# A decoder layer on 8 cores: how the feed-forward activations are turned and split into two fp16 parts

## The chip, the cores and the metric

One Trainium2 chip, all 8 of its cores, each with its own engines: TensorE (PE, its weight loads shown apart as PEld), VectorE (DVE), ScalarE (ACT), GpSimd (POOL) and SyncE (SP), which issues the transfers. The cores work on different parts of the batch and do not talk to each other. The metric is the device time of the slowest core in microseconds. Before the change three runs gave 495.77, 496.62 and 512.71 us, median 496.62.

## The reference, cut to what matters

The layer is self-attention with a time bias, cross-attention to a context, and a gated feed-forward block with block-wise 4-bit rounding of both operands of each product; a layer norm follows each of the three. The input is 128 x 128 x 256 in fp32. The part that the change touches is the product of the rounded `h` with the rounded down weights:

```python
def fp4_quant_dequant(x):
    xb = x.reshape(shape[:-1] + (shape[-1] // BLOCK, BLOCK))     # blocks of 16
    scale = jnp.max(jnp.abs(xb), axis=-1, keepdims=True) / 6.0
    idx = jnp.searchsorted(_MID, jnp.abs(xb / scale))
    q = _GRID[idx] * jnp.sign(xn) * scale
def fp4_linear(x, w):
    return jnp.einsum('bsk,nk->bsn', fp4_quant_dequant(x), fp4_quant_dequant(w))
gate = fp4_linear(x, w_gate)         # 256 -> 704
y = fp4_linear(x, w_up)
h = jax.nn.silu(gate) * y            # 704 wide
return fp4_linear(h, w_down)         # 704 -> 256
```

## The kernel before, in words

Each core works on 16 tiles of 128 tokens. A first loop (lines 405 to 467 for TensorE) does the self-attention of one tile per pass and prepares the weights beside it; it ends some 200 us into the span. A second loop, which the change touches, is a software pipeline of 20 steps `r`. In each step five tiles are in five stages: NORM1 (tile `o`), SCORES (`sc`), CONTEXT (`cx`), GATE (`ga`) and DOWN (`dn`), each one tile behind the stage before. Steps 4 to 15 have all five stages; the last four steps lose one stage each from the front. There is no planner: each engine's order of work is the order in which its own program is written, and an engine that waits on a semaphore holds up everything that stands behind it in its own program. PSUM is eight banks: `scores` (four banks) and `work` (four banks, called `bank[0]` to `bank[3]`).

Products with fp32 inputs are made as three products of fp16 parts: high x high, high x low, low x high (`PARTS`). So `h`, once rounded, has to be brought into a turned form (the 704 columns, padded to 768 = 6 x 128, on the partitions) and into a high and a low fp16 part. Before the change it goes like this, for tile `dn` of step r:

- At the end of step r-1 GpSimd finishes the rounding: `dequantise` for each half of 352 columns takes the rounding constant off (`tg`, line 870) and multiplies by the block's scale (`hq`, line 872). Between the two halves it works on the norm of the tile that leaves (`rsqrt_var`, `shift_of_mean`, lines 848 to 855).
- In step r ScalarE copies each half of `hq` to fp16 (`high_of_h`, line 720, into `hq16`), one copy ahead of the tanh of the first half of the gate, one behind the tanh of the second.
- GpSimd subtracts that from `hq` (`low_of_h`, line 879), both halves at the very start of its step, ahead of the variances of the other two norms.
- TensorE, behind the last product of the gate (line 483), waits for both halves (`hq0`, `hq1`), makes 12 fp16 transposes (line 359), six of the high part into `bank[0]` and six of the low part into `bank[1]`, and only then `first_scores(1)` (line 313), the second half of the score maxima's product, which VectorE waits for.
- ScalarE copies each turned part, 768 fp16 columns, to `hqt16` (line 783). TensorE makes 18 products with the down weights (line 492): 12 with the high part, and, after the scores of the step, 6 with the low part.

In the last two steps VectorE does the rounding's last operations itself (`take_off`, `scale_h`), and in the step before the last both `low_of_h`. In these two steps TensorE also makes 26 and 22 products whose results nobody reads (`stay_warm`, line 398).

## Time and profile before

| | |
|---|---|
| median of 3 runs | 496.62 us (495.77 to 512.71) |
| the profiled execution's own time | 494.8 us |
| its span, slowest core (7) | 493.3 us (the cores: 487.4 to 493.3) |
| busy, PE / DVE / ACT / POOL | 406.3 / 382.7 / 304.0 / 181.1 us |
| one full step of the second loop | 17.3 us |

The span is the time from the first to the last instruction of one core. A busy share is an average over stages with different limits. All rows shown are of core 7. The second loop runs from about 200 us to the end; a full step in it is the distance between two records of the same instruction, for example from 300.38 to 317.67 us for the first transpose of `h`.

### The profile page before, as it was taken

What the parts mean: (1) busy time and instruction counts of PE and PEld (TensorE: products, weight loads), DVE (VectorE), ACT (ScalarE), POOL (GpSimd) and SP (SyncE); (2) the same over time, 40 slices, a digit from 0 to 9 for tenths busy, and PEclk for the clock granted to TensorE, in tenths of its full rate; (3) what the DMA queues carried; (4) which work ended last, traced back from release to release, by engine and by line L of the source; (5) the groups of instructions that cost most, each with busy time, mean ns of one, the idle gap of its engine ahead of it and who ended that gap; (6) DMA issues with size and microseconds to landing.
All of it is one profiled execution on the core that took longest, in us unless ns stands there. A gap on an engine that the chain in (4) does not pass through costs nothing.

```text
span 493.3 us, 17300 instructions; the slowest of 8 cores (487.4 to 493.3 us)
## 1 busy us (share of the span) xinstructions
PE 406.3 (82%) x5876; PEld 293.1 (59%) x5876; DVE 382.7 (78%) x972; ACT 304.0 (62%) x595; POOL 181.1 (37%) x303
## 2 busy tenths in 40 slices
PE   1599888888979876879988888898888889778884
PEld 1466666665757754656666665666556566555452
DVE  3789898989644343489989988998898899888772
ACT  2377878687966566555675576567557657654132
POOL 1023232323012332015446534644653563355321
PEclk9789999999989999799999999999999999998889
DMA  7932121211442210010011011011101100000000
GB/s 205 297 124 24 14 24 16 23 13 20 62 138 25 35 44 23 2 24 23 3 33 25 12 35 33 3 35 34 22 15 34 35 3 12 13 12 2 12 11 23
DMA packets 42325, 19.00 MB, mean 39 GB/s; under 512 B 34048, under 2 KB 40192, under 8 KB 42112
## 3 DMA queue, kind: packets, MB, share of 16 engines
q1 hardware_dynamic: 42240, 17.90, 15.9%
q8 instruction: 49, 0.80, 0.7%
q14 instruction: 36, 0.29, 0.2%
HBM read 13.70 MB, written 4.19 MB: 36 GB/s over the span
## 4 chain that ended last, share of the span: by engine, by line
DVE 34%; issue 23%; PE 23%; POOL 10%; ACT 5%; DMA 2%; DVEq 2%; POOLq 1%; ACTq 0%; SPq 0%
DVE mx L970 8%; POOL hq L879 4%; PE work L284 3%; PE scores L483 3%; DVE tg L1099 2%; POOL tg L870 2%; PE work L359 2%; PE work L398 2%; PE work L300 2%; DVE xn_c L1099 2%; DMA xt_a<-xt 2%; PE work L347 2%; DVE q L946 2%; PE work L492 1%; POOL rstd_f L849 1%
## 5 line engine op out<-in xcount | busy, mean ns | idle before, releaser
L970 DVE TENSOR_REDUCE mx<-scores 128x8 bf16<-128x1024 f32 x64 | 76.8, 1224 | 7.6 <-PE scores L313 7.6
L611 ACT ACTIVATE e<-scores 128x1024 f32<-128x1024 f32 x64 | 62.4, 1035 | 7.3 <-PE scores L330 7.1
L483 PE MATMUL scores<-wgu,xqt 128*128 128x352 f16 x384 | 66.2, 316 | 0.0
L870 POOL TENSOR_TENSOR tg<-tg,hm 128x352 f32<-128x352 f32 x30 | 31.4, 1046 | 78.0 <-DVE tg L1112 78.0
L483 PEld LDWEIGHTS scores<-wgu,xqt 128*128 128x128 f16 x384 | 36.8, 99 | 19.7 <-issue 0.4
L492 PE MATMUL work<-wdn,hqt 128*128 128x256 f16 x288 | 39.5, 289 | 7.6 <-ACT hqt L783 7.6
L783 ACT ACTIVATE hqt<-work 128x768 f16<-128x768 f16 x32 | 24.2, 808 | 32.0 <-PE work L359 32.0
L636 ACT ACTIVATE scores<-bias_kq 128x1024 f32<-128x1024 f32 x32 | 32.8, 1024 | 17.7 <-DVE mx L970 17.6
L601 ACT ACTIVATE q<-work,qk_scale 128x256 f16<-128x256 f32 x96 | 40.5, 482 | 3.3 <-PE work L284 2.7
L347 PE MATMUL work<-e,v 128*32 128x128 f32 x1024 | 37.1, 285 | 4.2 <-issue 2.8
L840 POOL TENSOR_TENSOR wnorm<-wnorm,wmagic 128x384 f32<-128x384 f32 x12 | 11.9, 996 | 72.8 <-DVE wnorm L1041 72.8
L492 PEld LDWEIGHTS work<-wdn,hqt 128*128 128x128 f16 x288 | 27.4, 102 | 16.9 <-issue 12.8
L720 ACT ACTIVATE hq<-hq 128x352 f16<-128x352 f32 x32 | 15.9, 497 | 32.1 <-POOL hq L872 28.1
L347 PEld LDWEIGHTS work<-e,v 128*32 128x32 f32 x1024 | 27.4, 113 | 9.6 <-issue 7.0
L284 PE MATMUL work<-xt_a,wself 128*128 128x128 f16 x384 | 32.3, 236 | 0.0
L732 ACT ACTIVATE xqt<-scores 128x256 f16<-128x256 f32 x32 | 12.5, 391 | 24.6 <-PE scores L366 18.9
L284 PEld LDWEIGHTS work<-xt_a,wself 128*128 128x128 f16 x384 | 27.6, 107 | 0.0
L879 POOL TENSOR_TENSOR hq<-hq 128x352 f16<-128x352 f32 x30 | 25.6, 852 | 2.2 <-ACT hq L720 1.7
L872 POOL TENSOR_TENSOR hq<-tg,hs 128x352 f32<-128x352 f32 x30 | 23.6, 785 | 6.3 <-POOL tg L870 6.0
L359 PE MATMUL work<-ident,hq 128*128 128x128 f16 x192 | 13.3, 218 | 14.2 <-POOL hq L879 14.2
L353 PE MATMUL work<-small_sb,ct 128*128 128x128 f32 x128 | 20.4, 283 | 3.1 <-ACT ct L751 3.0
L946 DVE SCALAR_TENSOR_TENSOR q<-work,qk_scale,q 128x256 f16<-128x256 f32 x32 | 13.9, 477 | 11.4 <-ACT k L606 11.4
(163 smaller groups left out, 1029.3 us busy)
## 6 DMA issues: line engine op xcount, KB each, us to landing
wraw<-w_ffn SPq DMA_DIRECT2D x3, 768.0 KB, 16.4
xt_a<-xt SPq DMA_DIRECT2D x4, 512.0 KB, 15.6
x_o<-x SPq DMA_DIRECT2D x16, 128.0 KB, 3.0
ctx_dram<-ctx SPq DMA_DIRECT2D x16, 128.0 KB, 3.4
wraw<-ctxt SPq DMA_DIRECT2D x4, 512.0 KB, 8.8
att<-ctx_dram SPq DMA_DIRECT2D x16, 128.0 KB, 3.3
out<-y_sb SPq DMA_DIRECT2D x16, 128.0 KB, 1.8
wself<-w_self SPq DMA_DIRECT2D x2, 512.0 KB, 8.6
```

What stands on the lines that cost most here:

```text
L284: ins = pe.matmul(to[:, cols], w[:, w_part, c // KC, kc, (c % KC) * P:(c % KC + 1) * P], src[:, x_part, kc, :], start=(not biased and kc = ...
L347: ins = pe.matmul(to[c0:c0 + ROWS, (h // 4) * P:(h // 4 + 1) * P], a.v[:, side, h, :], a.e[:, g, idx, :], start=True, stop=True)
L483: ins = pe.matmul(scores[:, 2 * half + kind, 0:HALF], xqt16[:, x_part, c, :], wgu[:, w_part, c, at:at + HALF], start=(x_part + w_part + c ...
L492: ins = pe.matmul(bank[0][:, 0:D], hqt16[:, h_part, c * P:(c + 1) * P], wdn[:, w_part, c, :], start=(n == 0 and c == 0), stop=(n == len(PA ...
L601: ins = act.activation(flat(a.q[:, side, part, m, :, :]), src[:, 0:KC * P], ACT.Copy, scale=qk_scale[:, m:m + 1])
L611: act.activation(t.e[:, 2 * pair:2 * pair + 2, :, :].rearrange("p g h n -> p (g h n)"), scores[:, 2 * pair:2 * pair + 2, :].rearrange("p g ...
L636: return act.activation(scores[:, 2 * pair:2 * pair + 2, :].rearrange("p g (h n) -> p (g h) n", n=P), table[:, :].unsqueeze(1).broadcast_t ...
L783: act.activation(hqt16[:, part, :], bank[part].bitcast(F16)[:, 0:IP], ACT.Copy)\
L870: link(pool.tensor_tensor(tg[:, half, :], tg[:, half, :], hm[:, half, :], ALU.subtract))
L879: pool.tensor_tensor(hq16[:, 1, to], hq[:, half, :], hq16[:, 0, to], ALU.subtract)\
L946: ins = dve.scalar_tensor_tensor(flat(a.q[:, side, 1, m, :, :]), src[:, 0:KC * P], qk_scale[:, m:m + 1], flat(a.q[:, side, 0, m, :, :]), A ...
L970: dve.tensor_reduce(at[:, 2 * pair:2 * pair + 2, :, 0], scores[:, 2 * pair:2 * pair + 2, :].rearrange("p g (h k) -> p g h k", k=P), AX_X, ...
```

## The change: what it does

The fp32 `hq` (one array of 768 columns now, its padding zeroed once) is turned itself, and is split after that. TensorE waits for `hf0` and `hf1` (both halves rounded) where it waited for the split, and makes six fp32 transposes (three into `bank[3]`, three into `bank[1]`) instead of twelve fp16 ones. ScalarE copies each half, 128 x 384 in PSUM, to fp16: that is the high part. TensorE then subtracts the high part from what stands in PSUM, with one product of 384 columns per half with a negative identity, and ScalarE copies the rest: the low part. GpSimd's two subtractions (VectorE's in the step before the last) and ScalarE's two copies of `hq` before the turn are gone. The two products by which the high part is taken off stand behind `first_scores(1)`. `down` waits for the low part only in its third piece; its first piece now carries the wait for `stat_f` that stood at the transposes. `bank[3]` held only the queries' projection; that now waits for `ht0`, and the transposes for `q_low_b`. `stay_warm` writes to `bank[2]`.

```diff
-        hq = sb("hq", [P, 2, HALF])
-        hq16 = sb("hq16", [P, 2, IP], F16)
...
                 def down(n):
                     h_part, w_part = PARTS[n]
-                    pe.wait_ge(s["ht" + str(h_part)], dn + 1)
+                    if n == 0:
+                        at_least(pe, "stat_f", dn)
+                    if h_part:
+                        pe.wait_ge(s["ht0"], dn + 1)
+                        pe.wait_ge(s["ht1"], dn + 1)
...
+                    at_least(pe, "ht0", before(r, DOWN))
...
-                    pe.wait_ge(s["q_low_b"], TILES)
+                    pe.wait_ge(s["stat_n"], TILES)
...
-                    pe.wait_ge(s["hq0"], dn + 1)
-                    pe.wait_ge(s["hq1"], dn + 1)
-                    at_least(pe, "stat_f", dn)
-                    turn_split(bank[0], hq16, 0, IC).then_inc(s["ht_ps0"], 1)
+                    for part in range(2):
+                        pe.wait_ge(s["hf" + str(part)], dn + 1)
+                    at_least(pe, "q_low_b", before(r + 1, SCORES))
+                    turn_whole(bank[3], hq[:, 0:IC // 2 * P], IC // 2).then_inc(s["ht_ps0"], 1)
                     at_least(pe, "mt_b", before(r, SCORES))
                     at_least(pe, "stat_o", before(r + 1, NORM1))
-                    turn_split(bank[1], hq16, 1, IC).then_inc(s["ht_ps1"], 1)
+                    turn_whole(bank[1], hq[:, IC // 2 * P:IP], IC // 2).then_inc(s["ht_ps1"], 1)
                 if sc is not None:
                     first_scores(1)
                     if "maxima " + str(sc) in MEM_TILES:
                         keys_values("maxima " + str(sc))
                 if dn is not None:
+                    for part in range(2):
+                        pe.wait_ge(s["ht_high" + str(part)], dn + 1)
+                        pe.matmul(bank[3 - 2 * part][:, 0:IC // 2 * P], neg_ident[:, 0, :],
+                                  hqt16[:, 0, part * (IP // 2):(part + 1) * (IP // 2)], start=False, stop=True,
+                                  skip_group_check=True).then_inc(s["ht_rest" + str(part)], 1)
                     down(0)
...
-                def high_of_h(half, tile):
-                    act.wait_ge(s["hf" + str(half)], tile + 1)
-                    at_least(act, "ht_ps0", tile)
-                    act.activation(hq16[:, 0, half * HALF:(half + 1) * HALF], hq[:, half, :], ACT.Copy)\
-                       .then_inc(s["hh" + str(half)], 1)
+                def copy_h(part, half):
+                    return act.activation(hqt16[:, part, half * (IP // 2):(half + 1) * (IP // 2)],
+                                          bank[3 - 2 * half][:, 0:IP // 2], ACT.Copy)
...
-                        act.activation(hqt16[:, part, :], bank[part].bitcast(F16)[:, 0:IP], ACT.Copy)\
-                           .then_inc(s["ht" + str(part)], 1)
+                        copy_h(0, part).then_inc(s["ht_high" + str(part)], 1)
+                    for part in range(2):
+                        act.wait_ge(s["ht_rest" + str(part)], dn + 1)
+                        copy_h(1, part).then_inc(s["ht" + str(part)], 1)
...
-                    at_least(pool, "hh" + str(half), tile)
-                    pool.tensor_tensor(blocks(hq[:, half, :]), blocks(tg[:, half, :]), spread(hs[:, half, 0, :]),
+                    at_least(pool, "ht_ps1", tile)
+                    pool.tensor_tensor(blocks(hq[:, half * HALF:(half + 1) * HALF]), blocks(tg[:, half, :]), spread(hs[:, half, 0, :]),
                                        ALU.mult).then_inc(s["hf" + str(half)], 1)
 
-                def low_of_h(half, tile):
-                    to = slice(half * HALF, (half + 1) * HALF)
-                    pool.wait_ge(s["hh" + str(half)], tile + 1)
-                    at_least(pool, "ht_ps1", tile)
-                    pool.tensor_tensor(hq16[:, 1, to], hq[:, half, :], hq16[:, 0, to], ALU.subtract)\
-                        .then_inc(s["hq" + str(half)], 1)
-
-                if dn is not None and ga is not None:
-                    low_of_h(0, dn)
-                    low_of_h(1, dn)
```

On TensorE, in a full step (an excerpt around the turn of `h`; `hqt16` is the turned and split h, `ident16`, `small_sb` and `neg_ident` hold identities, `mx` the maxima), the order before was:

```order
L483 MATMUL scores<-wgu,xqt16 128x352
L359 MATMUL work<-ident16,hq16 128x128 [waits hq0,hq1,stat_f]
L359 MATMUL work<-ident16,hq16 128x128 x5
L359 MATMUL work<-ident16,hq16 128x128 [waits mt_b,stat_o]
L359 MATMUL work<-ident16,hq16 128x128 x5
L313 MATMUL scores<-xt_a,q 128x128 [waits h1]
L313 MATMUL scores<-xt_a,q 128x128 x7
L492 MATMUL work<-wdn,hqt16 128x256 [waits ht0]
L492 MATMUL work<-wdn,hqt16 128x256 x5
L492 MATMUL work<-wdn,hqt16 128x256 [waits ht0]
L492 MATMUL work<-wdn,hqt16 128x256 x5
L337 MATMUL work<-ident_bf,mx 128x128 [waits q_low_b,k_low,max_b0,max_b1,stat_o,ht1]
```

With the change the same place reads (lines stand one to three off, the helpers' names are the same):

```order
L482 MATMUL scores<-wgu,xqt16 128x352
L365 MATMUL work<-small_sb,hq 128x128 [waits hf0,hf1,q_low_b]
L365 MATMUL work<-small_sb,hq 128x128 x2
L365 MATMUL work<-small_sb,hq 128x128 [waits mt_b,stat_o]
L365 MATMUL work<-small_sb,hq 128x128 x2
L312 MATMUL scores<-xt_a,q 128x128 [waits h1]
L312 MATMUL scores<-xt_a,q 128x128 x7
L585 MATMUL work<-hqt16,neg_ident 128x384 [waits ht_high0]
L585 MATMUL work<-hqt16,neg_ident 128x384 [waits ht_high1]
L495 MATMUL work<-wdn,hqt16 128x256 [waits stat_f]
L495 MATMUL work<-wdn,hqt16 128x256 x11
L336 MATMUL work<-ident_bf,mx 128x128 [waits q_low_b,k_low,max_b0,max_b1,stat_o,ht1]
```

The transposes stand where they stood, with an earlier wait; the two products with the negative identity are new, behind the scores' product.

On GpSimd, from the second half's rounding (`tg`, `hq`) of one step to the score tile's split (`x1_16`) of the next, the order before was:

```order
L870 TENSOR_TENSOR tg<-tg,hm 128x352 [waits rnd1]
L872 TENSOR_TENSOR hq<-tg,hs 128x352 [waits pool_step,hh1]
L879 TENSOR_TENSOR hq16<-hq,hq16 128x352 [waits hh0,ht_ps1]
L879 TENSOR_TENSOR hq16<-hq,hq16 128x352 [waits hh1,ht_ps1]
L848 TENSOR_TENSOR var_o<-mv_o,eps 128x1 [waits stat_o]
```

and is now:

```order
L875 TENSOR_TENSOR tg<-tg,hm 128x352 [waits rnd1]
L877 TENSOR_TENSOR hq<-tg,hs 128x352 [waits pool_step,ht_ps1]
L853 TENSOR_TENSOR var_o<-mv_o,eps 128x1 [waits stat_o]
L854 TENSOR_TENSOR rstd_o<-var_o,neg_half 128x1 [waits pool_step]
L860 TENSOR_SCALAR shift_o<-mv_o,rstd_o 128x1 [waits rstd_o,x1]
```

Both subtractions are gone from between the rounding and the variances.

## Rows read from the trace of the kernel before

**Rows 1.** The page: span, and one group (columns: busy us, mean ns, idle before, releaser).
```profile
span 493.3 us, 17300 instructions; the slowest of 8 cores (487.4 to 493.3 us)
...
L970 DVE TENSOR_REDUCE mx<-scores 128x8 bf16<-128x1024 f32 x64 | 76.8, 1224 | 7.6 <-PE scores L313 7.6
```

**Rows 2.** GpSimd's subtractions, then the chain that ended last: start us, us, what.
```profile
298.39 1.74 POOL L879 TENSOR_TENSOR hq<-hq 128x352 f16<-128x352 f32 x2
...
317.67 0.83 PE work L359 x12
```

**Rows 3.** TensorE's instructions in order of time: start us, us, what, idle before.
```profile
298.34 1.07 PE L483 MATMUL scores<-wgu,xqt 128*128 128x352 f16 x6
300.38 0.83 PE L359 MATMUL work<-ident,hq 128*128 128x128 f16 x12 [0.97 <-POOL hq L879]
301.15 0.40 PE L313 MATMUL scores<-xt_a,q 32*128 32x128 f16 x8
301.99 1.47 PE L492 MATMUL work<-wdn,hqt 128*128 128x256 f16 x12 [0.44 <-ACT hqt L783]
...
309.52 0.63 PE L353 MATMUL work<-small_sb,ct 128*128 128x128 f32 x4 [0.22 <-ACT ct L751]
...
312.75 0.38 PE L546 MATMUL work<-q,neg_ident 128*128 128x256 f16 x2
313.09 0.41 PE L353 MATMUL work<-small_sb,ctx 128*128 128x128 f32 x2
```

**Rows 4.** VectorE's instructions in the same stretch.
```profile
299.90 0.51 DVE L1156 TENSOR_TENSOR hh<-hh,scores 128x352 f32<-128x352 f32 x1
...
301.66 1.23 DVE L970 TENSOR_REDUCE mx<-scores 128x8 bf16<-128x1024 f32 x1 [0.62 <-PE scores L313]
...
312.52 0.42 DVE L982 TENSOR_TENSOR ctx<-work,rden 128x256 f32<-128x256 f32 x1
```

**Rows 5.** ScalarE's instructions in the same stretch.
```profile
301.03 1.51 ACT L783 ACTIVATE hqt<-work 128x768 f16<-128x768 f16 x2 [1.95 <-PE work L359]
302.43 0.60 ACT L724 ACTIVATE y_sb<-r_f,shift_f,rstd_f 128x256 f32<-128x256 f32 x1
```

**Rows 6.** TensorE around steps 3 and 4, where the first tile reaches DOWN.
```profile
225.53 1.95 PE L483 MATMUL scores<-wgu,xqt 128*128 128x352 f16 x12
...
232.27 0.40 PE L313 MATMUL scores<-xt_a,q 32*128 32x128 f16 x8 [0.38 <-DVE hh L1156]
...
242.05 1.95 PE L483 MATMUL scores<-wgu,xqt 128*128 128x352 f16 x12
```

**Rows 7.** Groups by line, second loop (busy us, mean ns, idle before, releaser).
```profile
L732 ACT ACTIVATE xqt<-scores 128x256 f16<-128x256 f32 x32 | 12.5, 391 | 24.6 <-PE scores L366 18.9 <-PE scores L372 5.6
L751 ACT ACTIVATE ct<-work 128x512 f32<-128x512 f32 x16 | 9.5, 592 | 0.4 <-PE work L347 0.4
L372 PE MATMUL scores<-xqt,neg_ident 128*128 128x256 f16 x16 | 4.5, 280 | 0.8 <-ACT xqt L732 0.7
```

**Rows 8.** TensorE in the last steps.
```profile
449.58 3.03 PE L483 MATMUL scores<-wgu,xqt 128*128 128x352 f16 x12
...
473.79 0.83 PE L359 MATMUL work<-ident,hq 128*128 128x128 f16 x12 [1.44 <-POOL hq L879]
475.39 3.79 PE L492 MATMUL work<-wdn,hqt 128*128 128x256 f16 x18 [0.77 <-ACT hqt L783]
478.97 4.96 PE L398 MATMUL work<-wgu,ident 128*128 128x512 f16 x22
...
485.37 2.13 PE L492 MATMUL work<-wdn,hqt 128*128 128x256 f16 x18 [0.77 <-ACT hqt L783]
```

**Rows 9.** VectorE in the last steps.
```profile
472.94 0.98 DVE L1099 TENSOR_TENSOR tg<-hh,hs 128x352 f32<-128x352 f32 x1
...
477.10 0.52 DVE L1099 TENSOR_TENSOR tg<-hh,hs 128x352 f32<-128x352 f32 x1
...
480.25 0.53 DVE L1199 TENSOR_TENSOR hq<-tg,hs 128x352 f32<-128x352 f32 x1 [0.24 <-DVE tg L1194]
```

More of the change, by code:

```diff
@@ L71 @@
     "score_b0 score_b1 exp_b0 exp_b1 pv_b ct_b tok_b ctxn_b cn_ps_n cn_n wo_n stat_n rstd_n "
-    "x2_norm xq_c xt_ps_c xt_high_c xt_rest_c xt_c gate0 up0 gate1 up1 tanh0 tanh1 h0 h1 rnd0 rnd1 hf0 hf1 hh0 hh1 hq0 hq1 "
-    "ht_ps0 ht_ps1 ht0 ht1 down_c stat_f rstd_f shift_f y y_out0 y_out1 "
+    "x2_norm xq_c xt_ps_c xt_high_c xt_rest_c xt_c gate0 up0 gate1 up1 tanh0 tanh1 h0 h1 rnd0 rnd1 hf0 hf1 "
+    "ht_ps0 ht_ps1 ht_high0 ht_high1 ht_rest0 ht_rest1 ht0 ht1 down_c stat_f rstd_f shift_f y y_out0 y_out1 "
     "dve_step pool_step"
@@ L174, in build @@
         hs = sb("hs", [P, 2, 3, HALF // BLK])
-        hq = sb("hq", [P, 2, HALF])
-        hq16 = sb("hq16", [P, 2, IP], F16)
+        hq = sb("hq", [P, IP])
         hqt16 = sb("hqt16", [P, 2, IC * P], F16)
@@ L397, in stay_warm @@
                 for _ in range(times):
-                    pe.matmul(bank[3][:, 0:moving.shape[-1]], stationary, moving, start=True, stop=True)
+                    pe.matmul(bank[2][:, 0:moving.shape[-1]], stationary, moving, start=True, stop=True)
             pe.wait_ge(s["init_done"], 1)
@@ L763, in _ @@
                     copy_queries(0, bank[3]).then_inc(s["q_b"], 1)
-                if dn is not None:
-                    high_of_h(0, dn)
                 if ga is not None:
@@ L774, in _ @@
                     gate_tanh(1)
-                if dn is not None:
-                    high_of_h(1, dn)
                 if sc is not None and "maxima " + str(sc) in MEM_TILES:
@@ L830, in _ @@
             pool.memset(a.v[:, :, :, HD:HD + 1], 1.0)
-            pool.memset(hq16[:, :, I:IP], 0.0).then_inc(s["init_done"], 1)
+            pool.memset(hq[:, I:IP], 0.0).then_inc(s["init_done"], 1)
             pool.wait_ge(s["init_done"], 1)
@@ L1196, in scale_h @@
                 def scale_h(half, tile):
-                    at_least(dve, "hh" + str(half), tile)
-                    at_least(dve, "hq" + str(half), tile)
-                    dve.tensor_tensor(blocks(hq[:, half, :]), blocks(tg[:, half, :]), spread(hs[:, half, 0, :]),
+                    at_least(dve, "ht_ps1", tile)
+                    dve.tensor_tensor(blocks(hq[:, half * HALF:(half + 1) * HALF]), blocks(tg[:, half, :]), spread(hs[:, half, 0, :]),
                                       ALU.mult).then_inc(s["hf" + str(half)], 1)
-                def low_of_h(half, tile):
-                    to = slice(half * HALF, (half + 1) * HALF)
-                    dve.wait_ge(s["hh" + str(half)], tile + 1)
-                    at_least(dve, "ht_ps1", tile)
-                    dve.tensor_tensor(hq16[:, 1, to], hq[:, half, :], hq16[:, 0, to], ALU.subtract)\
-                       .then_inc(s["hq" + str(half)], 1)
                 def output_sum():
@@ L1303, in _ @@
                         scale_h(1, ga)
-                        for half in range(2):
-                            low_of_h(half, ga)
                     if dn is not None:
```

## The prediction

> **What bounds the kernel now.** The page comes first: a span of 493.3 us [rows 1] in which no engine is busy all the time. So the question is which wait ends last in the stage that the change touches. Next, the chain that ended last, in order of time. In the full steps of the second loop it repeats: VectorE's last norm statistics, GpSimd's variance work, GpSimd's rounding of the second half of `h`, GpSimd's two subtractions, TensorE's transposes of `h`, the scores' product behind them, VectorE's maxima, and round again through VectorE's whole program. One turn takes 17.29 us, from a transpose at 300.38 to the same one at 317.67 [rows 2, 3].
>
> Then each engine in order of time, in one such step. The last product of the gate starts at 298.34 and TensorE then stands idle 0.97 us for GpSimd's subtractions [rows 3], which run from 298.39 to 300.13 [rows 2]. The transposes start at 300.38, the scores' product at 301.15 [rows 3], and VectorE's second maxima at 301.66, after an idle 0.62 us [rows 4]. The whole program has 7.6 us of this wait [rows 1], some 0.6 us in each of the 12 steps from the second DOWN tile on. In the first DOWN step GpSimd is early, the transposes cost nothing extra, and the scores' product waits for something else: VectorE's own product `hh` [rows 6]. That is the next releaser in line everywhere. One step ran without the wait: from 225.53 to 242.05 at the gate's products, 16.52 us [rows 6]. It had no DOWN tile in its first half, so it is a floor to the period rather than a forecast of it.
>
> **The change, part by part,** in the frame of the step at 300 us.
>
> *GpSimd:* two subtractions, 1.74 us a step, go [rows 2]. TensorE's wait ends at 298.39 instead of 300.13, plus some 0.1 us; by then it is still at the gate's product. Six gate products take 1.07 us and twelve take 1.95 [rows 3, 6], so one goes every (1.95 - 1.07) / 6 = 0.147 us and the next instruction can issue after six of them (298.34 + 0.9 = 299.25), so the transposes start at 299.25, bound by TensorE, 1.13 us earlier. If that cover were gone, the wait for rounding would cost at most what exceeds 299.25; it has 0.75 us of slack.
>
> *TensorE, transposes:* four fp32 transposes take 0.63 us from first start to last end [rows 3]; a transpose alone is 0.28 long, so they follow each other by (0.63 - 0.28) / 3 = 0.117 us. Twelve fp16 ones take 0.83, alone 0.22, so 0.055 apart [rows 3]. Six at 0.117 are 0.70 us against twelve at 0.055, 0.66 us: costed at nothing. They end at 299.95.
>
> *The scores' product* does not gain 1.13 us. It waits for VectorE's `hh` product, which ends at 299.90 + 0.51 = 300.41 [rows 4], so it starts at 300.51 against 301.15: 0.64 earlier. VectorE's maxima follow at 301.02, when VectorE is just free. The whole wait of 0.62 us goes; that is all that VectorE's own order can give here.
>
> *ScalarE:* the two copies before the turn go, both outside the chain. Behind the turn, two copies of 768 fp16 columns become four of 384 fp32 columns. No row has this size: the bounds are 391 ns for 256 columns and 592 ns for 512 [rows 7]; in proportion it is 491 ns, and as neighbours overlap by about 0.1 us, one copy per 0.40 us. The pair of old copies holds ScalarE from 301.03 to 302.43, where the next instruction starts [rows 5].
>
> *TensorE, the subtraction:* 280 ns for 256 columns [rows 7] makes about 330 ns for 384, 0.16 us apart. They stand behind the scores' product, whose eight small products issue in about half of their 0.40 us [rows 3]: 300.51 + 0.21 = 300.72, the first result at 301.05. The high copies are done by then (the first transposes end at 299.6, high copies from 299.95 to 300.85), so this hides them. The low copies start at 301.05 + 0.15 = 301.20 and the next ScalarE instruction at 301.20 + 0.80 = 302.00 instead of 302.43 [rows 5]: **0.43 us earlier**. The high products with the down weights start near 301.0 instead of 301.99 [rows 3] and get out of the way of the maxima's transposes.
>
> *What is late next.* From 302.43 on ScalarE's norm copies, the copy of the turned maxima, the exponentials, TensorE's weighted values and the gate's products follow one another almost without idle time; all of it comes 0.43 us earlier. In one place this second chain waits for VectorE: the turn of the context at 313.09 comes right after `ctx`, 312.52 + 0.42 = 312.94 [rows 3, 4], while TensorE was free near 312.98 (two 256-column products from 312.75). That adds 0.11 us. So the second chain's period is 17.29 - 0.54 = 16.75 us, VectorE's own is 17.29 - 0.62 - 0.1 = 16.57 us, and the longer one rules: **0.54 us a step**. Its bounds are 0, if the low copies come 0.4 us later than worked out, and 17.29 - 16.52 = 0.77 us [rows 6].
>
> 12 steps x 0.54 = 6.5 us. In the first DOWN step nothing was won by the wait, and the four copies there end some 0.7 us later on an engine with 0.6 us of idle time behind it: -0.1 us.
>
> *The end.* In the step before the last the transposes wait 1.44 us for GpSimd at 473.79 [rows 8]. They now start when the gate's products let them, near 472.2. From there to the first down product it took 1.60 us (475.39); now 0.65 to the first high copy, 0.49 for it, and so on through the second half and its subtraction, 1.85 us: 474.05, so 1.35 earlier. Products that nobody reads follow and end at 483.9 [rows 8]; now at 482.5. VectorE's rounding is done at 480.25 + 0.53 = 480.78 [rows 9] and stays hidden. In the last step the 0.25 us of the longer way is paid once more: 1.35 - 0.25 = 1.1 us.
>
> Does taking work off GpSimd also speed up VectorE? In a full step the instructions beside the two subtractions keep their length: the `hh` product at 299.90 takes 0.51 us [rows 4], as elsewhere, so I add nothing. In the step before the last one does not: at 472.94 a product with both inputs in SBUF takes 0.98 us [rows 9] where the same line takes 0.52 at 477.10 [rows 9]. Its gain of 0.45 us lands on VectorE's rounding, which the unread products hide. The Trainium skill ("SBUF — State Buffer", "Who interferes with whom") says that VectorE with two SBUF inputs contends with a GpSimd instruction that reads SBUF, and with one input does not. By that rule alone the sum would be 0 more in full steps and, without the cover, 0.45 more at the end; the trace agrees with both halves of it.
>
> **The sum:** 6.5 - 0.1 + 1.1 = 7.5 us. The profiled execution's own time of 494.8 becomes 487.3. It stands 1.8 us below the median of the runs, 496.62, so that becomes **489.1 us**, 1.5% less.
>
> **The rivals.**
>
> *A, the forecast:* 0.4 to 0.65 us a step and the end as worked out, 486.5 to 491. Chance 0.53.
>
> *B, the ring is looser, and the clock helps.* The period comes down to VectorE's own, 0.72 us a step, 8.6 us. At the end 18 down products take 3.79 us after an idle stretch and 2.13 us at full granted clock [rows 8]; if the shorter gap keeps TensorE at 2.4 GHz there, 1.7 us more. With 1.1 it is 11.4 - 0.1: 485.3 us. For it: 16.52 us once in the trace. Against it: the second chain has hardly any idle time. Chance 0.19.
>
> *C, one wait takes the other's place.* TensorE, ScalarE and TensorE again now hand the data over four times where it was twice. If each hand-over costs 0.1 us more than I took, or the high copies are late for the subtraction, the low copies end at 302.4 or later, and ScalarE's chain keeps 17.3 us: 494 to 497 us. For it: ScalarE's instruction behind `hqt` follows at once, without idle time [rows 5]. Chance 0.23.
>
> *D, slower, by the clock.* Twelve gate products take 1.95 us at full granted clock [rows 6] and 3.03 us where it had fallen to 1.2 GHz for a time [rows 8], and the down products 1.7 us more. If the other spacing of TensorE's work (its idle stretch moves behind the scores) made it fall once in every full step, both of these would cost 2.8 us x 12 = 33 us, against 7.5 won: 522 us. It turns the sign from 7.5 / 12 = 0.63 us a step on. Against it: the idle time gets shorter, not longer, and in the full steps of the trace the clock stays up. Chance 0.05.
>
> That the change does not do what it says is excluded by the order of instructions: both subtractions are gone and the wait is on the rounding.
>
> **How the numbers follow.** 2% is 9.9 us, about what a measurement of this kernel can tell from no change. Faster by more needs 486.7 or less: B, and the upper edge of A: 0.2. Slower by more is D: 0.05. The rest, 0.75, is within 2%. The range runs from B to the first half of C: 484.5 to 495.
>
> **What would show it.** The second maxima's wait of 0.6 us gone in 12 steps; the transposes directly behind the gate's product; the scores' product waiting for `hh`; ScalarE's `y_sb` copy 0.4 us earlier against `hh`; a period near 16.75 us, with small waits of VectorE for tanh in place of the old one. The forecast is wrong if the period stays at 17.3, or if the copies before `y_sb` start more than 0.4 us after the subtraction ought to end.

## The result, and the profile after

The changed kernel takes 490.29 us in the median of 4 runs (489.36 to 490.98), beside 496.62 of the kernel before. The ratio is 0.987, 95% interval 0.983 to 0.990: 1.3% faster, so within 2%. A second measurement (the first experiment below) gave 489.15 us in the median of 6 runs and a ratio of 0.984 (0.981 to 0.988). Runs in which the cores of one die show a lower granted clock than the others and take longer are left out of every median and ratio here.

The page of the slowest core, now core 3, shows the span, the busy shares, and the groups that answer to those of [rows 1] and to the GpSimd and ScalarE lines of the change (columns: busy us, mean ns, idle before, releaser).

```profile
span 489.2 us, 17090 instructions; the slowest of 8 cores (480.9 to 489.2 us)
...
PE 407.4 (83%) x5812; PEld 295.8 (60%) x5812; DVE 380.9 (78%) x970; ACT 293.0 (60%) x595; POOL 159.6 (33%) x273
...
L965 DVE TENSOR_REDUCE mx<-scores 128x8 bf16<-128x1024 f32 x64 | 76.8, 1224 | 0.9 <-PE scores L312 0.5
...
L727 ACT ACTIVATE hqt<-work 128x384 f16<-128x384 f32 x64 | 28.0, 488 | 43.3 <-PE work L365 35.4
```

The wait of VectorE's maxima for the scores' product, 7.6 us in [rows 1], is down to 0.5. GpSimd is busy 21.5 us less than the 181.1 us before. A ScalarE copy of 384 columns takes 488 ns.

TensorE in one full step, where [rows 3] show the step before:

```profile
301.00 1.07 PE L482 MATMUL scores<-wgu,xqt 128*128 128x352 f16 x6
301.90 0.82 PE L365 MATMUL work<-small_sb,hq 128*128 128x128 f32 x6
303.21 0.40 PE L312 MATMUL scores<-xt_a,q 32*128 32x128 f16 x8 [0.49 <-DVE hh L1151]
303.55 0.50 PE L585 MATMUL work<-hqt,neg_ident 128*128 128x384 f16 x2
303.88 1.47 PE L495 MATMUL work<-wdn,hqt 128*128 128x256 f16 x12
```

The transposes follow the gate's product without a gap, the scores' product waits for `hh` instead, and TensorE does not stand idle ahead of the two new products (ScalarE waits for their result, 0.56 us in the next rows). VectorE in the same step:

```profile
300.59 0.52 DVE L1145 SCALAR_TENSOR_TENSOR hh<-th,scores 128x352 f32<-128x352 f32 x1 [0.27 <-ACT th L723]
...
303.72 1.23 DVE L965 TENSOR_REDUCE mx<-scores 128x8 bf16<-128x1024 f32 x1
...
307.07 0.57 DVE L1123 TENSOR_SCALAR xm_c<-xn_c 128x256 uint32<-128x256 uint32 x1
```

The second maxima no longer wait; a small wait for the tanh has come instead. ScalarE in the same step, from the second tanh on, and one period earlier its copy of the turned maxima:

```profile
289.51 0.58 ACT L627 ACTIVATE mt<-work 128x512 bf16<-128x512 bf16 x1
...
300.01 0.47 ACT L723 ACTIVATE th<-scores 128x352 f32<-128x352 f32 x1
302.55 0.87 ACT L727 ACTIVATE hqt<-work 128x384 f16<-128x384 f32 x2 [2.06 <-PE work L365]
303.98 0.87 ACT L727 ACTIVATE hqt<-work 128x384 f16<-128x384 f32 x2 [0.56 <-PE work L585]
304.74 0.60 ACT L731 ACTIVATE y_sb<-r_f,shift_f,rstd_f 128x256 f32<-128x256 f32 x1
305.23 0.59 ACT L731 ACTIVATE x<-r_o,shift_o,rstd_o 128x256 f32<-128x256 f32 x1
305.97 0.42 ACT L799 ACTIVATE x<-x 128x256 f16<-128x256 f32 x1
306.29 0.58 ACT L627 ACTIVATE mt<-work 128x512 bf16<-128x512 bf16 x1
```

The period is 306.29 - 289.51 = 16.78 us. Behind the low copies ScalarE has four instructions in a row without idle time. TensorE waits for the last of them (0.54 us at 307.02). The chain that ended last, followed through this step, goes from these four to the exponentials, through TensorE's projections and gate products, VectorE's norm sum `r_n`, first maxima and `hh`, then the scores' product, the two new products and the low copies. So what this text calls ScalarE's chain is, by length, about half TensorE's work: 8.7 us of the 16.78, against 3.4 on ScalarE. GpSimd is not on it.

To compare kernels step by step I take the starts of ScalarE's copy `cn_n`, which stands in every step once, and add up the twelve intervals from step 4 on. This sum hardly depends on the core (by 0.4 us at most), while the first 200 us do: on the eight cores of the kernel before step 4 came at 239.0 to 244.6 us, on those of the changed kernel at 238.8 to 248.6. The third column runs from the same copy in step 4 to the end of the core's span, lowest and highest of the eight cores. The last one is the length of the 26 unread products in the step before the last; it tells whether the lower clock fell on them (they take 5.78 us at 2.4 GHz, granted clock 1.00 over them in the kernel before).

| kernel | most intervals | sum of twelve | step 4 to the end | 26 products |
|---|---|---|---|---|
| before | 17.29 | 208.13 | 248.3 to 249.7 | 5.78 |
| changed | 16.78 | 201.66 | 240.5 to 242.2 | 6.9 to 8.6 |
| changed, second measurement | 16.79 | 201.73 | 240.4 to 242.1 | 6.9 to 8.5 |
| before, without the low part | 16.87 | 202.67 | 240.6 to 242.4 | 5.8, once 7.5 |
| changed + ScalarE's old copies | 16.80 | 202.34 | 239.6 to 242.6 | 5.8 to 8.4 |
| changed + one GpSimd subtraction | 16.79 | 201.65 | 239.0 to 239.3 | 5.8 |
| changed + two GpSimd subtractions | 17.18 | 206.87 | 244.5 to 244.8 | 5.8 |
| changed + one ScalarE copy | 17.19 | 205.96 | 243.3 to 245.4 | 5.8 to 7.5 |
| changed, high part taken off first | 17.35 | 208.70 | 246.1 to 246.3 | 5.8 |
| changed, `y_sb` late | 16.53 | 199.27 | 236.7 to 236.9, once 238.5 | 5.8, once 7.5 |
| the same, without the low part of x1 | 16.37 | 197.55 | 236.4 to 236.9 | 7.0 to 7.5 |
| changed, without the 26 products | 16.78 | 201.69 | 237.8 to 238.0 | none |
| both: `y_sb` late, no products | 16.53 | 199.32 | 235.4 to 235.7 | none |

(us; core 3, and core 1 for the last line but one. The third and fourth columns are over all eight cores. Each row is one profiled execution; within it the sums of the eight cores differ by 0.4 us at most. Of the kernels that ran only once, in the table's order, the times were 488.95, 491.52, 487.03, 492.00, 495.50, 494.70 and 486.04 us; they hold the scatter of the first 200 us, so the columns are compared and not these.)

### The profile page after: what moved, and what is told of

Same layout as the page of the kernel before. It is cut to its first block, busy times and chain, and to the rows that moved or that the text cites. A ratio compares the mean times of both kernels' runs of the same rounds, so it can differ in the third digit from the quotient of the medians.

```text
span 489.2 us, 17090 instructions; the slowest of 8 cores (480.9 to 489.2 us)
## 1 busy us (share of the span) xinstructions
PE 407.4 (83%) x5812; PEld 295.8 (60%) x5812; DVE 380.9 (78%) x970; ACT 293.0 (60%) x595; POOL 159.6 (33%) x273
## 4 chain that ended last, share of the span: by engine, by line
PE 39%; DVE 25%; issue 17%; ACT 13%; DMA 2%; DVEq 1%; ACTq 1%; POOL 1%; SPq 0%; POOLq 0%
PE scores L482 8%; DVE mx L965 8%; PE work L293 5%; PE work L346 4%; PE work L283 3%; ACT e L620 3%; PE work L352 3%; PE work L397 2%; PE work L299 2%; DMA xt_a<-xt 2%; DVE q L941 2%; PE scores L312 2%; DVE hh L1151 2%; ACT mt L627 1%; ACT ct L758 1%
## 5 line engine op out<-in xcount | busy, mean ns | idle before, releaser
L482 PE MATMUL scores<-wgu,xqt 128*128 128x352 f16 x384 | 65.1, 313 | 0.0
L727 ACT ACTIVATE hqt<-work 128x384 f16<-128x384 f32 x64 | 28.0, 488 | 43.3 <-PE work L365 35.4
L495 PE MATMUL work<-wdn,hqt 128*128 128x256 f16 x288 | 36.3, 273 | 0.0
L723 ACT ACTIVATE th<-scores 128x352 f32<-128x352 f32 x32 | 15.0, 467 | 24.8 <-PE scores L482 24.8
L1145 DVE SCALAR_TENSOR_TENSOR hh<-th,scores 128x352 f32<-128x352 f32 x32 | 16.5, 516 | 10.1 <-ACT th L723 9.8
L890 POOL TENSOR_TENSOR x<-x,x 128x256 f16<-128x256 f32 x16 | 13.3, 829 | 28.9 <-ACT x L799 28.9
```

The lines of the kernel that those rows point to most:

```text
L482: ins = pe.matmul(scores[:, 2 * half + kind, 0:HALF], xqt16[:, x_part, c, :], wgu[:, w_part, c, at:at + HALF], start=(x_part + w_part + c ...
L495: ins = pe.matmul(bank[0][:, 0:D], hqt16[:, h_part, c * P:(c + 1) * P], wdn[:, w_part, c, :], start=(n == 0 and c == 0), stop=(n == len(PA ...
L727: return act.activation(hqt16[:, part, half * (IP // 2):(half + 1) * (IP // 2)], bank[3 - 2 * half][:, 0:IP // 2], ACT.Copy)
```

## The experiments

Theory 1: GpSimd's subtractions held the transposes and with them the scores' product; with them gone, the chain through ScalarE's copies sets the period. Theory 2: the gain is ScalarE's lighter load, or the other order on TensorE, and GpSimd's part did not matter.

**The changed kernel again**, no edit, five rounds.

> The changed kernel once more, to tell the size of the gain from the noise of the first 200 us. The steps of the second loop and the end gave 7.5 us between the two traces, but the slowest core reached the loop 4.6 us later. If that lateness is chance, the ratio over more runs comes out near 0.985 (7.5 us less); if it belongs to the change, near 0.991 or above.

Measured: 489.15 us, ratio 0.984 (0.981 to 0.988), so 7.8 us less. The latest core reached step 4 at 246.1 us, against 248.6 in the first trace. That the late start does not belong to the change shows in the mean of the eight cores' spans: it fell by 7.1 us, from 492.1 (26 runs) to 485.0 (10 runs of both measurements), and the mean from step 4 to the end fell by the same 7.1, from 248.6 to 241.5. The intervals of both measurements hold the predicted 7.5 us.

**The kernel before, without the low part's subtraction** (VectorE's `low_of_h` in the step before the last is left out too).

```diff
-                    pe.wait_ge(s["hq0"], dn + 1)
-                    pe.wait_ge(s["hq1"], dn + 1)
+                    pe.wait_ge(s["hh0"], dn + 1)
+                    pe.wait_ge(s["hh1"], dn + 1)
...
-            pool.memset(hq16[:, :, I:IP], 0.0).then_inc(s["init_done"], 1)
+            pool.memset(hq16[:, :, :], 0.0).then_inc(s["init_done"], 1)
...
-                if dn is not None and ga is not None:
-                    low_of_h(0, dn)
-                    low_of_h(1, dn)
```

> The kernel before, with the subtraction that makes the low part left out (the low part is zero), everything else as it was: ScalarE's two copies of hq, twelve fp16 transposes, two copies of the turned parts. Theory 1 (GpSimd's subtractions held the transposes, ScalarE's chain is next): VectorE's wait of 0.6 us before the second maxima goes and the period falls from 17.29 to 16.5 to 16.6 us, slightly below the 16.78 of the changed kernel, since the old pair of copies costs ScalarE 1.4 us after the transposes and needs no subtraction in between. Theory 2 (the gain comes from ScalarE's lighter load or the new order on TensorE): the period stays at 17.2 or more.

Measured: one run, 488.95 us; a period of 16.87 us and 202.67 for the twelve. Theory 2 falls: with ScalarE's copies and TensorE's transposes as they were, 5.5 of the 6.5 us are there. But 16.87 is not the 16.5 to 16.6 expected. Where the rest went shows in VectorE's instructions in order of time, shortly after its second maxima, for which it did not wait.

```profile
302.31 0.68 DVE L1115 TENSOR_SCALAR xs_c<-xs_c 128x16 f32<-128x16 f32 x1
302.91 0.28 DVE L1088 RECIPROCAL hs<-hs 128x22 f32<-128x22 f32 x1
```

An instruction of 16 columns takes 0.68 us; the same one takes 0.18 in the changed kernel. GpSimd's subtraction that makes the low part of x1 runs at that moment (302.29 to 302.96), and the chain that ended last in this trace stays on VectorE through this place. The experiment without the low part of x1 takes this up.

**The changed kernel with ScalarE's two old copies** (GpSimd and VectorE wait for them before they overwrite `hq`, as before the change).

```diff
+                if dn is not None:
+                    act.wait_ge(s["hf0"], dn + 1)
+                    act.activation(spare[:, 0, :], hq[:, 0 * HALF:(0 + 1) * HALF], ACT.Copy).then_inc(s["hh0"], 1)
                 if ga is not None:
                     gate_tanh(0)
...
                     gate_tanh(1)
+                if dn is not None:
+                    act.wait_ge(s["hf1"], dn + 1)
+                    act.activation(spare[:, 1, :], hq[:, 1 * HALF:(1 + 1) * HALF], ACT.Copy).then_inc(s["hh1"], 1)
```

> The changed kernel with ScalarE's two old copies of hq put back in their old places; their result is read by nobody. Theory 1: they lie in ScalarE's idle time (1.5 us before the first tanh, 2.1 us behind the second), so the period stays at 16.78 (up to 16.85). Theory 2 (ScalarE's load): 2 x 0.5 us come back, a period of 17.3 or more.

Measured: 16.80 us, 202.34 for the twelve (0.7 more, in the last of them). ScalarE's load as such is not what was won.

**One and two GpSimd subtractions more.** The edit for two:

```diff
                 if ga is not None and cx is not None:
+                    for n in range(2):
+                        pool.tensor_tensor(spare[:, n, :], spare_in[:, :], spare[:, 2, :], ALU.subtract)
                     dequantise(1, ga)
```

> The changed kernel with two GpSimd subtractions of 128 x 352 put ahead of the rounding of the second half, nearly the amount of work that was removed (1.74 us); their result is read by nobody. Theory 1: the rounding is ready 0.8 us after the gate's product ends, so the transposes start 0.8 us later and the scores' product 0.4 us later: a period of 17.1 to 17.3 and VectorE waits again before the second maxima. Theory 2: no change, 16.8.

> The changed kernel with one GpSimd subtraction (0.85 us) ahead of the rounding of the second half, read by nobody. The rounding is ready 0.94 us before TensorE gets to the transposes, so nearly all of it is hidden: a period of 16.8 to 16.9, against the 17.2 that two of them gave. If the cost were proportional to GpSimd's work instead, it would be 17.0.

Measured: two of them 17.18 us and 206.87, one 16.79 and 201.65, as without. So 0.85 us on GpSimd cost nothing and 1.7 us cost 0.4 us a step. (With one of them the run took 487.03 us, less than the changed kernel. The table says why: the loop is the same, and its 26 products kept the higher clock.) TensorE with two of them, core 3:

```profile
300.37 0.85 PE L367 MATMUL work<-small_sb,hq 128*128 128x128 f32 x6 [0.57 <-POOL hq L881]
301.67 0.70 PE L587 MATMUL work<-hqt,neg_ident 128*128 128x384 f16 x2
```

TensorE waits 0.57 us for GpSimd, as it waited 0.97 in [rows 3]. VectorE's waits grow by the 0.40 us that the period does: 0.23 us before its second maxima, where the changed kernel has none, and 0.44 for the tanh, where that has 0.27. Which of them sets the period shows in the chain that ended last, one turn on:

```profile
313.76 1.67 POOL spare L906 x2
...
317.56 0.84 PE work L367 x6
...
318.85 0.85 DVE mx L971
```

It is the ring of the kernel before: GpSimd's variance work, the two added subtractions, the rounding, the transposes, the scores' product, VectorE's second maxima, and round through VectorE. The longer wait for the tanh lies beside it.

**The high part taken off ahead of the scores' product.** The loop with the two products moves from ahead of `down(0)` to right behind the transposes:

```diff
                     turn_whole(bank[1], hq[:, IC // 2 * P:IP], IC // 2).then_inc(s["ht_ps1"], 1)
+                    for part in range(2):
+                        pe.wait_ge(s["ht_high" + str(part)], dn + 1)
+                        pe.matmul(bank[3 - 2 * part][:, 0:IC // 2 * P], neg_ident[:, 0, :],
...
                 if dn is not None:
-                    for part in range(2):
-                        pe.wait_ge(s["ht_high" + str(part)], dn + 1)
-                        pe.matmul(bank[3 - 2 * part][:, 0:IC // 2 * P], neg_ident[:, 0, :],
...
                     down(0)
```

> The changed kernel with the two products that take the high part off moved ahead of the scores' product on TensorE. Theory 1: they wait for ScalarE's high copies (ready 1.5 us after the transposes start), which holds the scores' product 0.5 to 0.7 us back, so VectorE waits again before its second maxima, while ScalarE's low copies come 0.4 us earlier: a period of 16.9 to 17.2. Rival (the place does not matter, since ScalarE's chain alone sets the period): 16.4 to 16.8.

Measured: 17.35 us, 208.70 for the twelve: above the expected 16.9 to 17.2, and no better than the kernel before. TensorE in this kernel, core 3:

```profile
303.21 0.70 PE L580 MATMUL work<-hqt,neg_ident 128*128 128x384 f16 x2 [0.46 <-ACT hqt L727]
303.85 0.40 PE L312 MATMUL scores<-xt_a,q 32*128 32x128 f16 x8
```

And its VectorE behind them:

```profile
304.36 1.23 DVE L965 TENSOR_REDUCE mx<-scores 128x8 bf16<-128x1024 f32 x1 [0.64 <-PE scores L312]
```

The wait before the second maxima is back with 0.64 us, this time held by ScalarE's high copies. ScalarE's `y_sb` comes 3.89 us behind the end of the tanh here, against 4.26 in the changed kernel, and that helps nobody: VectorE is what is late. Beside that wait the collision is back on the chain that ended last: the `hs` of 22 columns beside GpSimd's x1 subtraction takes 0.60 us instead of 0.17, which my 16.9 to 17.2 did not hold. So the place of the two products behind the scores' product is worth all of the gain in the full steps.

**One more ScalarE copy behind the low copies.**

```diff
                         copy_h(1, part).then_inc(s["ht" + str(part)], 1)
+                    act.activation(spare[:, :], wgu[:, 0, 0, 0:IP // 2], ACT.Copy)
```

> The changed kernel with one more ScalarE copy of 128 x 384 right behind the two low copies, read by nobody. Theory 1 (the chain through ScalarE sets the period of the changed kernel): all of it comes back, 0.4 us for 0.4 us, a period near 17.2. Rival (VectorE's own order sets it, ScalarE has slack): 16.8 to 16.9.

Measured: 17.19 us, 205.96 for the twelve, 0.41 us for a copy that holds ScalarE 0.42 us (it starts at 301.06, the next instruction at 301.48). So this chain has no slack in the changed kernel.

**`y_sb` behind the exponentials.**

```diff
-                if tile_of(r - 1, DOWN) is not None:
-                    output(tile_of(r - 1, DOWN))
...
                     exponentials(a, "b", 0, sc)
                     exponentials(a, "b", 1, sc)
+                if tile_of(r - 1, DOWN) is not None:
+                    output(tile_of(r - 1, DOWN))
```

> The changed kernel with ScalarE's last norm (y_sb, 0.5 us) moved from ahead of the next tile's norm to behind the exponentials. Theory 1: the chain gets 0.4 to 0.5 us shorter, until VectorE's own order rules at 16.5 us: 0.2 to 0.3 us a step, about 3 us in all, ratio to the kernel before 0.979 to 0.983. Rival (VectorE rules already): no change against the changed kernel.

Measured: 16.53 us, 199.27 for the twelve, 2.4 less than the changed kernel. The time is 486.56 us in the median of 3 runs, ratio 0.976 (0.968 to 0.984); this interval is wide, and the sum over the steps tells more. ScalarE got 0.5 us out of its chain and only 0.25 us arrived: another engine took over.

**The same, with the low part of x1 left out** (it is zero; TensorE and ScalarE wait for `x1_high` where they waited for `x1_split`, so the subtraction no longer holds them either).

```diff
-                    pool.wait_ge(s["x1_high"], o + 1)
-                    at_least(pool, "xt_ps_b", o)
-                    pool.tensor_tensor(x1_16[:, 1, :], x1[:, o % 3, :], x1_16[:, 0, :], ALU.subtract)\
-                        .then_inc(s["x1_split"], 1)
```

> The changed kernel with the late y_sb copy, and with GpSimd's subtraction that makes the low part of x1 left out (that part is zero). VectorE has hardly an idle moment left in the late-copy kernel, and one of its small instructions takes 0.45 us instead of 0.12 beside that subtraction. If VectorE's own order sets its period, the 0.3 us go: 16.2 to 16.3 instead of 16.53. If ScalarE's chain still sets it, 16.5.

Measured: 16.37 us, 197.55 for the twelve. VectorE in the kernel with the late copy alone (core 3):

```profile
314.96 0.45 DVE L1089 TENSOR_SCALAR hs<-hs 128x22 f32<-128x22 f32 x1
315.32 0.41 DVE L1094 TENSOR_TENSOR xn_c<-x,xs_c 128x256 f32<-128x256 f32 x1
```

The same two instructions without GpSimd's subtraction beside them:

```profile
303.13 0.11 DVE L1086 TENSOR_SCALAR hs<-hs 128x22 f32<-128x22 f32 x1
303.31 0.42 DVE L1091 TENSOR_TENSOR xn_c<-x,xs_c 128x256 f32<-128x256 f32 x1
```

From the small instruction's start to the next one's it is 0.36 us, and 0.18 without GpSimd beside it: 0.18 less, close to the 0.16 us between the periods. I had taken the instruction's length (0.33 us) for its cost; part of it had been overlapped. So VectorE's program without this collision takes 16.37 us a step, and the periods of four kernels can be booked against it:

| | collision with GpSimd's x1 subtraction | waits | sum | measured |
|---|---|---|---|---|
| before | 0.33 (`xn_c`) | 0.60 for the scores' product | 17.30 | 17.29 |
| changed | 0.30 (`xm_c`) | 0.13 for the tanh | 16.80 | 16.78 |
| no low part | 0.50 (`xs_c`) | about 0 | 16.87 | 16.87 |
| `y_sb` late | 0.18 (`hs`) | 0 | 16.55 | 16.53 |

(Each entry is a distance between two starts, less the same distance in the kernel without collision and wait.) The entries rest on one step each and are read off, not tested one by one; the last row's is tested. The table says where VectorE's time goes, not what each entry is worth. In the kernel before, the chain that ended last runs through `xn_c`. In the changed kernel it does not run through `xm_c`; without the collision VectorE might only wait longer for the tanh there, and no run shows which.

The 16.37 us are not free of GpSimd either. In every kernel here VectorE makes `hm` once for each half of `h`, and for the second half it takes more than twice as long (the kernel without the low part of x1, core 3):

```profile
306.58 0.34 DVE L1095 TENSOR_SCALAR hm<-tg 128x352 uint32<-128x352 uint32 x1
...
308.76 0.74 DVE L1095 TENSOR_SCALAR hm<-tg 128x352 uint32<-128x352 uint32 x1
```

The next `hm` instruction takes 0.73 us against 0.34, and while both of the long ones run GpSimd rounds the first half (308.14 to 309.30, 309.50 to 310.29). That is some 0.8 us a step, more than any collision in the table. That GpSimd is the cause is argued from the times alone; no run moved this work.

**Without the 26 unread products of the step before the last.**

```diff
-                    stay_warm(ident16[:, :], wgu[:, 0, 0, 0:4 * P], 26 if ga is not None else 22)
+                    stay_warm(ident16[:, :], wgu[:, 0, 0, 0:4 * P], 0 if ga is not None else 22)
```

> The changed kernel without the 26 products that nobody reads in the step before the last (the 22 of the last step stay). In the trace they run from 460.2 to 467.2 while the gate's inputs are ready at 461. If TensorE then runs at 1.2 GHz for the 24 gate products, they take 7 us instead of 3.9: a gain of 2.9 us; if it comes back to 2.4 GHz on the way, up to 4.6 us. Rival (the products pay for themselves): no gain or a loss, as the down products and the last step also fall to 1.2 GHz.

Measured: 484.78 us (484.34 to 485.08), ratio 0.974 (0.967 to 0.981). TensorE in the changed kernel, core 3:

```profile
459.70 0.66 PE L365 MATMUL scores<-small_sb,xq 128*128 128x128 f32 x2 [3.08 <-DVE xq L1241]
460.15 7.06 PE L397 MATMUL work<-wgu,ident 128*128 128x512 f16 x26
467.05 0.27 PE L371 MATMUL scores<-xqt,neg_ident 128*128 128x256 f16 x1
467.16 3.93 PE L482 MATMUL scores<-wgu,xqt 128*128 128x352 f16 x24
470.93 0.82 PE L365 MATMUL work<-small_sb,hq 128*128 128x128 f32 x6
```

And without the products, core 1:

```profile
456.10 0.66 PE L365 MATMUL scores<-small_sb,xq 128*128 128x128 f32 x2 [3.08 <-DVE xq L1241]
457.44 0.37 PE L371 MATMUL scores<-xqt,neg_ident 128*128 128x256 f16 x1 [0.68 <-ACT xqt L739]
457.60 5.88 PE L482 MATMUL scores<-wgu,xqt 128*128 128x352 f16 x24
464.52 0.85 PE L365 MATMUL work<-small_sb,hq 128*128 128x128 f32 x6 [1.05 <-POOL hq L877]
```

From the turn of `xq` to the turn of `h` it is 11.23 us with them and 8.42 without. The gate's products lose 1.95 us to the lower clock (the granted clock is 0.63 over them, so they run at 1.2 GHz most of the time), and the unread products ahead of them take 7.06. From step 4 to the end this is 240.6 - 237.9 = 2.7 us on this core, 4.2 on those whose 26 products took 8.5. Against a version whose products kept the higher clock it is 239.1 - 237.9 = 1.2.

**Both, and both with 10 of the 26 left.**

```diff
-                    stay_warm(ident16[:, :], wgu[:, 0, 0, 0:4 * P], 26 if ga is not None else 22)
+                    stay_warm(ident16[:, :], wgu[:, 0, 0, 0:4 * P], 10 if ga is not None else 22)
```

> The late y_sb copy and the missing 26 products in one kernel. They act in different stretches (full steps, and the step before the last), so the gains add: 3 us and 4.5 us below the changed kernel, near 482 us, ratio 0.969 to 0.972. Rival (they overlap, since the end waits for the same things): no better than 0.974.

> The same with 10 of the 26 products left. At about 0.2 to 0.4 us each they end 2 to 4 us after the gate's inputs are ready, and the gate's products then run faster by at most the 2 us that they lost to 1.2 GHz: within 1 us of the kernel without them, more likely 0.5 to 1 us slower.

Measured: both edits 482.69 us (481.56 to 483.98), ratio 0.972 (0.970 to 0.974), the fastest version here: 2.8% under the kernel before. From step 4 to the end it takes 235.5 us, 1.2 less than with the late copy alone.

With 10 products left 485.16 us in the median of 3 runs, ratio 0.977 (0.975 to 0.980), 2.5 us slower where I had said 0.5 to 1. TensorE on one of its cores, core 0:

```profile
453.69 0.41 PE L365 MATMUL scores<-small_sb,xq 128*128 128x128 f32 x2 [3.08 <-DVE xq L1241]
453.94 2.32 PE L397 MATMUL work<-wgu,ident 128*128 128x512 f16 x10
...
462.13 1.40 PE L365 MATMUL work<-small_sb,hq 128*128 128x128 f32 x6 [1.99 <-POOL hq L877]
...
464.59 2.66 PE L495 MATMUL work<-wdn,hqt 128*128 128x256 f16 x18
```

The stretch from `xq` to `h` is 8.44 us, the same as without the ten: VectorE and GpSimd end it. On three cores (0, 2 and 4) the lower clock then falls on the transposes and the down products, and step 4 to the end takes 236.6 us; on the other five it takes 235.5, as in the version with none. So the ten are worth nothing and sometimes cost 1.1 us. The rest of the 2.5 us does not come from behind step 4: in the profiled execution the slowest core is one of the five (235.45 us), and it reached step 4 at 249.05 us, where the latest core of the version with none reached it at 245.29. In the mean of the eight cores' spans over all their runs the two versions are 0.8 us apart (479.1 and 478.3). Why the slowest core starts the loop late in this version, by chance or not, stays open.

## Why the prediction was right, and where not

It said 489.1 us, range 484.5 to 495; measured were 490.29 and 489.15. The mechanism of the full steps was right; the sum for the end came out near by luck. Point by point:

- *The wait for GpSimd is the one to go, and `hh` is next.* Right, shown by the rows above, by the kernel without the low part, and by the two doses. Slack of GpSimd: I said 0.75 us; a dose of 0.85 was still free and 1.7 was not.
- *The transposes cost nothing more.* Six take 0.82 us against 0.83 in [rows 3].
- *ScalarE's next instruction comes 0.43 us earlier.* 491 ns were taken for a copy of 384 columns and 488 measured. From the end of the tanh to `y_sb` it was 302.43 - 297.83 = 4.60 us (the end of the second tanh, read in that trace, and [rows 5]) and is 304.74 - 300.48 = 4.26: 0.34 us. The difference lies in ScalarE's idle 0.56 us for the subtraction.
- *0.54 us a step, 6.5 for twelve, -0.1 for the first.* Measured 208.13 - 201.66 = 6.47 us on core 3; the first DOWN step lost nothing. Most full steps gained 0.51 us and a few gained more.
- *Which chain rules.* That ScalarE's does is shown by the added copy, 0.41 us for 0.42. VectorE's own period was said to be 16.57 us and is 16.37 plus 0.18 to 0.50 for a collision. The collision was inside the 17.29 and could have been read there, as `xn_c` took 0.76 us in that trace and 0.42 elsewhere.
- *GpSimd's relief does not speed VectorE up in full steps.* The removed subtractions: right. But their removal shifts the third one, and that does change its price to VectorE. The Trainium skill ("SBUF — State Buffer", "Who interferes with whom") names VectorE instructions with two SBUF inputs and those in a two-port mode as the ones that collide, and lists `tensor_scalar` among those that can enter such a mode. The prediction gave the rule without its second kind. In these traces the instruction that was hit beside the x1 subtraction was a two-input product in one kernel (`xn_c`, before) and a `tensor_scalar` in the others (`xm_c`, `xs_c`, `hs`), so the trace agrees with both kinds.
- *The end, 1.1 us.* This is the step that failed: 1.35 us were to come from the 1.44 us wait for GpSimd, and they did not. From step 4 to the end core 3 went from 248.46 to 240.64 us, of which the loop is 6.47, so 1.35 is left; on half the cores (242.1) about nothing is left. The wait for GpSimd is gone, but the gate's products ahead of it end later: TensorE stands idle 3.08 us for `xq`, where it stood 0 to 0.45 on seven cores and 1.73 on one, and the 26 unread products behind it take 6.9 to 8.5 us on all cores instead of 5.78. On core 3 it is 11.33 us from the turn of `xq` to the turn of `h` before and 11.23 now, a gain of 0.10. The way from the transposes to the first down product is 0.21 us longer, twice. What pays is the clock: the 18 down products of the step before the last ran mostly at 1.2 GHz before (3.4 to 3.8 us on seven of eight cores; granted clock 0.54 over them on core 7) and take 2.13 at 2.4 GHz now, 1.66 us, which was my rival B's bonus. The sum is 0.10 - 0.21 + 1.66 - 0.21 = 1.34. The lower clock moved from one stretch to another. The two groups of cores of the changed kernel differ by just this: 26 products of 7.0 us go with 240.6, of 8.5 us with 242.1. What decides where it falls stays open; with the late `y_sb` the idle time is the same 3.08 us, and on seven cores the 26 products took 5.78.

The lower clock of rival D did not come up in the full steps. Of rival B came the clock's part and not the period. Rival C's mechanism is there in small (ScalarE waits 0.56 us for the two new products, and its `y_sb` comes 0.34 us earlier instead of 0.43), not its price.

## What to carry to other kernels

A removed wait gives what the next releaser allows, not its own length: 1.74 us of GpSimd's work and 0.97 of TensorE's wait were 0.54 us a step. Write down, for the loop that repeats, each engine's own period and each chain's, and look for the second longest before you price the first. And when a product stands between two engines that hand data to and fro, put it behind the work that a third engine waits for: the same two products in the other place cost the whole gain. Once a wait is gone, read the chain again: the added GpSimd work brought the old ring back, the added ScalarE copy did not.

## What the runs showed that I had not expected

A GpSimd subtraction of 256 columns costs VectorE 0.18, 0.30, 0.33 or 0.50 us, by which instruction it happens to meet; an instruction of 16 columns went from 0.18 to 0.68 us. And products that keep the clock up can cost more than the clock: 26 of them took 7.06 us ahead of work that lost 1.95 us without them. Where the lower clock falls at the end is not fixed by the kernel: cores with the same instructions differ by 1.5 us there, so times that are 2 us apart (487.03 and 489.15 with the same loop) can be told apart only by their traces. And moving work between engines changed the length of instructions that nobody had touched: the price of a GpSimd instruction has to be read again wherever it lands.
